# Comparison numbers and layer 2's ranks kept in PSUM in a graph network on one core

## What was changed

`layer_pass` starts with a copy of `iota` into PSUM bank 5, under the name `lines`, and the three comparisons read `lines`. In layer 2 the sum of ranks and totals is written back to bank 6 in place of the SBUF tile `place`, and the product reads it from there. Two waits move with it: PE's next ranks wait for the product (`place_step`) and no longer for the sum (`place_taken`), and DVE's wait for the previous reduction stands before the product. The count pass, `message_pass` and `bucket_pass` are as they were.

```diff
-        NODES, WINDOW, RANKS, COUNTS = 2, 3, 6, 7
+        NODES, WINDOW, LINES, RANKS, COUNTS = 2, 3, 5, 6, 7
+
+        lines = bank(LINES, 2 * HALF + 1)
...
                         if rank:
-                            at_least(pe, place_taken, n)
+                            at_least(pe, place_step, n)
                             nc.tensor.matmul(bank(RANKS, C * BK), before_b[:, :], b.rearrange("p c b -> p (c b)"),
...
                         nc.vector.tensor_tensor(
-                            hot[:, s], iota[:, 1:2 * HALF + 1].unsqueeze(1).to_broadcast([P, C, 2 * HALF]),
+                            hot[:, s], lines[:, 1:2 * HALF + 1].unsqueeze(1).to_broadcast([P, C, 2 * HALF]),
                             key[:, columns(i, s)].unsqueeze(2).to_broadcast([P, C, 2 * HALF]), ALU.is_equal
...
-                        nc.vector.tensor_scalar(spread[:, s, :], iota[0:U, 0:W], shift[:, bass.ds(n, 1)], None,
+                        nc.vector.tensor_scalar(spread[:, s, :], lines[0:U, 0:W], shift[:, bass.ds(n, 1)], None,
                                                 ALU.is_equal).then_inc(spread_ready, 1)
...
-                        nc.vector.tensor_tensor(bucket_b[:, s], iota[:, 0:BK].unsqueeze(1).to_broadcast([P, C, BK]),
+                        nc.vector.tensor_tensor(bucket_b[:, s], lines[:, 0:BK].unsqueeze(1).to_broadcast([P, C, BK]),
                                                 etf[:, columns(i, s)].unsqueeze(2).to_broadcast([P, C, BK]),
...
+                    ranks = bank(RANKS, C * BK).rearrange("p (c b) -> p c b", c=C)
+
                     def take_ranks(i, s):
...
-                        at_least(dve, slots_made, n)
-                        nc.vector.tensor_tensor(place, bank(RANKS, C * BK).rearrange("p (c b) -> p c b", c=C),
+                        nc.vector.tensor_tensor(ranks, ranks,
                                                 begun_at[:, TRIPLE[s], :].unsqueeze(1).to_broadcast([P, C, BK]),
                                                 ALU.add).then_inc(place_taken, 1)
...
                         dve.wait_ge(place_taken, n + 1)
-                        nc.vector.tensor_tensor(place, place, bucket_b[:, s], ALU.mult).then_inc(place_step, 1)
+                        at_least(dve, slots_made, n)
+                        nc.vector.tensor_tensor(place, ranks, bucket_b[:, s], ALU.mult).then_inc(place_step, 1)
...
+                    nc.vector.tensor_copy(lines, iota[:, :]).then_inc(lines_made, 1)
+                    dve.wait_ge(lines_made, 1)
```

More of the change, by code:

```diff
@@ L245, in gnn_program @@
         types_ready = psem("types_ready")
+        lines_made = psem("lines_made")
         norm_turned = psem("norm_turned")
```

## What the kernel has to compute

```python
h = relu(layernorm(x))
for l in range(3):                       # _rgcn_layer
    m = einsum(h, W[l])[et, src]         # one 64x64 matrix for each type
    norm = 1 / max(count of edges with this (dst, et), 1)
    h = segment_sum(m * norm[dst, et], dst) + h @ W_root[l] + bias[l]
    if l < 2: h = relu(h)
x = x + h
h = relu(layernorm(x))
f = silu(edge_attr @ Wf1.T + bf1) @ Wf2.T + bf2
agg = segment_sum(f * (h @ Wl.T + bl)[dst], src)     # this time by src, which is not sorted
x = x + layernorm(h + agg) * gamma + beta
```

## The kernel as it stood

| what | value |
|---|---|
| median of 3 runs | 18416.69 us (18415.8 to 18439.77) |
| profiled execution: its own time, its span | 18430.85 us, 18429.0 us |
| busy share of the span | PE 63%, PE weight loads 53%, DVE 45%, ACT 9%, POOL 70% |
| POOL's largest group: the gathers of `layer_pass`, L874 | 8600 instructions, 9074.0 us busy, 2875.5 us idle just before them |
| DMA engines | 74 GB/s mean over the span |

### Its profile

One profiled execution on the slowest core, in us unless ns is written; L12 is line 12 of the kernel. 1 busy time (PEld: TensorE's weight loads), 2 busy tenths in 40 slices (PEclk: granted clock), 3 DMA queues, 4 the chain that ended last, 5 costly groups with the idle time before them and its releaser, 6 DMA issues. The chain is left out here.

```text
span 18429.0 us, 358727 instructions
## 1 busy us (share of the span) xinstructions
PE 11660.1 (63%) x104679; PEld 9758.6 (53%) x104679; DVE 8232.3 (45%) x16136; ACT 1581.9 (9%) x5062; POOL 12902.5 (70%) x12542
## 2 busy tenths in 40 slices
PE   2326656656566666666577777777666666666698
PEld 1216555555555555555455555555544544455497
DVE  6624433333444444444466666666621111111198
ACT  0000000000000000000000000000022222222200
POOL 3767777776777777777477777777657777777700
PEclk5557776676656666666677777777767676666799
DMA  3333333333222222222422222222223333333354
GB/s 70 51 78 97 83 76 77 77 77 70 63 61 62 62 62 62 62 62 62 116 59 59 60 59 59 60 59 59 58 70 83 83 83 83 83 83 83 81 142 120
DMA packets 2236344, 1362.40 MB, mean 74 GB/s; under 512 B 1453939, under 2 KB 2032452, under 8 KB 2233638
## 3 DMA queue, kind: packets, MB, share of 16 engines
q1 hardware_dynamic: 1718909, 912.64, 19.2%
q0 software_dynamic: 403680, 430.74, 12.1%
q10 hardware_dynamic: 113668, 17.99, 0.6%
HBM read 1163.65 MB, written 199.34 MB: 74 GB/s over the span
## 5 line engine op out<-in xcount | busy, mean ns | idle before, releaser
L874 POOL DMA_INDIRECT rows<-h_table,idx_ring x8600 | 9074.0, 1055 | 2875.5 <-issue 2532.2
L896 PE MATMUL ps<-xn,rows 128*64 128x96 f32 x37500 | 2890.5, 323 | 4187.7 <-DMA rows<-h_table,idx_ring 4187.3
L896 PEld LDWEIGHTS ps<-xn,rows 128*64 128x64 f32 x37500 | 2440.8, 188 | 4454.9 <-issue 3487.6
L1162 POOL DMA_INDIRECT bucketed<-xn,slot_ring x3125 | 3031.0, 970 | 1133.2 <-issue 915.9
L1021 DVE TENSOR_TENSOR loc_or_attr<-ps,norm 128x480 f32<-128x480 f32 x1875 | 1232.2, 657 | 5430.8 <-PE ps L896 5181.6
L905 PE MATMUL ps<-wpair,loc_or_attr 128*60 128x64 f32 x30000 | 3120.3, 286 | 1.3 <-ACT nodes_sb L979 1.2
L905 PEld LDWEIGHTS ps<-wpair,loc_or_attr 128*60 128x60 f32 x30000 | 3037.3, 197 | 2.0 <-issue 1.7
L1009 DVE TENSOR_TENSOR xn<-iota,key 128x960 f32<-128x960 f32 x1875 | 2150.0, 1147 | 10.2 <-PEq L296 9.7
L1289 DVE TENSOR_TENSOR xn<-ps,rows 128x320 f32<-128x320 f32 x625 | 307.2, 491 | 3265.6 <-PE ps L1208 3241.9
L1177 PE MATMUL ps<-ident,loc_or_attr 128*128 128x128 f32 x1875 | 441.4, 360 | 1445.9 <-DMA loc_or_attr<-in_edge_attr_dram 1445.9
L1177 PEld LDWEIGHTS ps<-ident,loc_or_attr 128*128 128x128 f32 x1875 | 228.1, 163 | 1992.4 <-issue 1992.4
(11 more groups left out here) (211 smaller groups left out, 10453.0 us busy)
## 6 DMA issues: line engine op xcount, KB each, us to landing
norm<-norms_table SPq DMA_DIRECT2D x3750, 120.0 KB
rows<-h_table,idx_ring POOLq DMA_INDIRECT x9375
loc_or_attr<-bucketed SPq DMA_DIRECT2D x726, 162.5 KB, 2.2
loc_or_attr<-in_edge_attr_dram SPq DMA_DIRECT2D x625, 160.0 KB
xn<-in_dst_dram SPq DMA_DIRECT2D x625, 96.0 KB
bucketed<-xn,slot_ring POOLq DMA_INDIRECT x3125
xn<-in_dst_dram SPq DMA_DIRECT2D x625, 64.0 KB
idx_ring<-idx SPq DMA_DIRECT2D x1720, 2.5 KB
```

What stands on the lines that cost most here:

```text
L874: nc.gpsimd.indirect_dma_start(out=rows[:, s, c, :], out_offset=None, in_=htab, in_offset=bass.IndirectOffsetOnAxis(ap=idx_ring[:, s, c:c ...
L896: ins = nc.tensor.matmul(ps[h * D:(h + 1) * D, at:at + HALF], rows[:, s, c, :], hot[:, s, c, h * HALF:(h + 1) * HALF], start=True, stop=True)
L1162: nc.gpsimd.indirect_dma_start(out=bucketed, in_=msgs[:, s, c, :], in_offset=None, out_offset=bass.IndirectOffsetOnAxis(ap=slot_ring[:, s, ...
```

## Timing with the edit

The edit saved 5.2% of the run time.

The changed kernel takes 17472.06 us in the median of 4 runs (17469.82 to 17476.87), against 18422.07 us in the 4 runs of the kernel before on the same chip. The ratio is 0.9483, with a 95% interval of 0.9467 to 0.95. The forecast was 17465 us, in a range of 17440 to 17520 us with the upper end stretched to 17580 us.

A forecast was written before the change was run, and what follows sets the result against it. POOL's issue of gathers was taken to bound the three layers. 18430.85 us less 955.6 us of holds plus 3 us of copies gave 17478 us, 17465 us for the median; range 17440 to 17520 us, upper end stretched to 17580 us.

The forecast's parts named there:

- The pace: In all three layers POOL sets the time, issuing gather after gather: 1.084 + 0.305 us each in layer 2.
- The holds: Layer gathers are held beside DVE instructions with two SBUF inputs; all holds should go, 252.9, 264.1 and 438.6 us by layer.
- Gathers come 8 to 13% closer together: In the layers a faster POOL issues gathers this much closer; DMA engines, busy for 28 to 34%, have room.
- DVE's cost: In the layers, 12 ns more each for hot matrix, buckets and product reading PSUM; some 0.04 us per layer 2 step, hidden.
- The bound of a doubling: Upper bound for DVE's hot matrix, buckets and product: each takes twice as long with an operand from PSUM.
- The moved wait: In layer 2 PE's first rank matmul now waits for the product; claimed cost: nothing.
- 0.54 us of cover: In layer 2's timeline, the time from the product's end to PE's first rank matmul, less 12 ns, hiding the moved wait.
- the second cover: If the first cover were gone, PE's waiting for rows in layer 2, 1.91 us per step, would still hide the wait.
- PE did not become the pace: Rival: at a low clock, for instance 0.55, PE paces layer 2; about 17800 us. Chance 0.05, shared with DVE as pace.
- The spread as the only holder: Rival: only the single-input spread comparison holds POOL, at most 43 us; some 18375 us. Chance 0.04, shared with nothing freed.
- PSUM is dear: Rival: five DVE instructions take twice as long, DVE paces layer 2, which grows 931 us; about 18845 us. Chance 0.03.
- the threshold of 2.77 us: Extra DVE time per layer 2 step from which the kernel would be slower: 1.94 us of cover and 517/625.

The follow-up runs named there:

- the pair of extra instructions: The changed kernel with one more 512-column DVE instruction per layer step: 17900.47 us with two SBUF tensors, 17502.26 us with one of them from PSUM.
- The run with three extra instructions: The changed kernel with three more DVE instructions per layer step, after the spread, each reading one PSUM tensor: 18304.07 us, ratio 0.9937.
- ranks alone: The changed kernel with its three comparisons reading SBUF again, only layer 2's ranks staying in PSUM: 18368.75 us, ratio 0.9999 to the kernel before.
- ranks last: Layer 2's ranks moved to PSUM when the comparisons already read it: from 17596.88 us without that edit to 17470 to 17482 us with it.

## Looking back

### Why the prediction was right

**The pace.** Right: POOL's issue of gathers set the time of the three layers, the gap of 0.305 us between two of them did not change, and nothing else moved in to fill the time.

**The holds.** Right: they were counted as 955.6 us and 959.8 us went, by layer 254.1 (2471.3 - 2217.2), some 265.7 (3214.1 less 3125/3123 of 2946.5) and 440.1 us (3388.6 - 2948.5). That a second SBUF input is the cause was argued from three gathers; the pair of extra instructions showed it, and the length of a hold, what is left of the DVE instruction less 0.12 us, fits 2240 of the 2244 held gathers. That it is the reading of the row numbers that has to wait was argued too, and no run tells it from another access of POOL to SBUF. "Gathers come 8 to 13% closer together" was the fall of the gather's duration alone; with the gap of 0.305 us the distance between two gathers falls by 6 to 10%.

**DVE's cost.** The 12 ns more per instruction had the wrong sign: the product went from 653 to 649 ns, the sum that now writes PSUM from 665 to 667 ns. The spread, taken as unchanged, went from 237 to 266 ns in the median. The bound of a doubling was far off. Neither mattered to the time.

**The moved wait.** "Cost: nothing" was right, the reason given for it only in part. I had read 0.54 us of cover from a timeline; PE now waits 161.4 us for the product in 612 steps, 0.26 us each, and 0.49 us in the step shown. Between its sums and its ranks PE has nodes and window to do, and these became shorter while the stretch's granted clock went up (below). PE's rows of the kernel before, over 9060 to 13320 us:

```profile
L905 PE MATMUL ps<-wpair,loc_or_attr 128*60 128x64 f32 x9824 | 1024.1, 287 | 0.4 <-ACT nodes_sb L979 0.4
...
L926 PE MATMUL ps<-x,before_b 128*128 128x490 bf16 x613 | 320.5, 523 | 0.0
...
L916 PE MATMUL ps<-xn,nodes_sb 60*64 60x64 f32 x1230 | 265.1, 311 | 2.6 <-DVE wide L1036 2.6
```

A matmul of the nodes took 287 ns and takes 264 ns, one of the window 311 and 266 ns. With 16 and 2 of them in a step this makes 0.46 us by the means, most of the cover of 0.54 us; no run isolates it. What hides the wait now is the second cover that I named, PE's 1.32 us per step before its sums. The run with three extra instructions shows what the wait costs once that is gone too.

**The rivals.** PE did not become the pace: its clock rose where the rival needed it to fall. The spread as the only holder is refuted by two runs. "PSUM is dear" did not happen; the run with 2.04 us of extra DVE work reached 18304 us, and this shows that the threshold of 2.77 us was too high. I had not seen the loop, nor that the granted clock of this stretch would be lower: by my sum 2.04 us more would lengthen layer 2 by 0.10 x 625 = 63 us and leave the kernel 517 - 63 = 454 us faster than before, and it was 135 us faster (18304 against 18439 us). In the traces layer 2, from its first gather to its last, took 4706 us instead of 4419 us before, 287 us more where the sum had 63 us.

**Open.** Which access of a gather to SBUF is held. Why ranks alone gain nothing is shown for layer 2 against a later trace of the kernel before, not against one of the same group. What the lower clock adds to the loop with three extra instructions.

### What to carry to other kernels

Where POOL's indirect DMAs set the pace, look at the spread of their durations, not at the mean: a fixed median with a long tail says that something holds them, and the timeline names it. One operand in PSUM is enough to free them, at no cost to DVE here; but free every such instruction, since those that are left meet the gathers that the others used to shift (ranks alone gave nothing, ranks last gave some 115 us; the buckets in layer 1 went from 2 to 104 us of holds when only the hot matrix was freed). When a buffer is reused in place, the wait that moves with it can close a loop between two engines: put the instruction that ends the wait first in its engine's order.

### What was not expected of the hardware

The granted clock of PE, a mean over its two levels of 1.2 and 2.4 GHz, rose in layer 2, where PE has the most work and lost idle time (1299 us of the stretch before, 1101 us now). The stretch of layer 2 in the changed kernel, with PE's clock in the third column from the right:

```profile
8365.00:12365.00 4000.00, 2899.13 (x31250) 2379.40 (x31250) 2890.49 (x4995) 339.84 (x1875) 2957.99 (x3135) 0.80 0.31 72
```

It was 0.74; layer 1 stayed at 0.63. PE was busy for 2899 instead of 3141 us with the same matmuls, and this goes with PE reaching the product earlier, so that the moved wait shows.

A hold can go either way. A spread of 60x64 from SBUF takes 234 to 492 ns beside the gathers, and no gather beside it more than 1002 ns. In the trace of the kernel with the spread from SBUF, the 81 spreads that start 0.50 to 0.55 us after a gather's start take 410 to 459 ns, while all that start in the gather's first 0.45 us take 235 to 240 ns. The instructions with two SBUF tensors mostly kept their own time and held the gathers, for up to 1.1 us each, or 1.5 us where two followed one another. They give way as well when the gather comes first by a little: at 1627.82 us of the kernel before a gather and a hot matrix start together, the gather takes 0.94 us and the hot matrix 1.19 us (median 1.144 us).

The Trainium skill (SBUF — State Buffer, section "Who interferes with whom") infers that `tensor_tensor` does not hold descriptor generation, since it takes the read side only. For the indirect gathers here, which also read their row numbers from SBUF, such an instruction does hold the DMA's issue: 398 us for one per step. Whether it is descriptor generation that waits or the reading of the row numbers, no run here shows.
